# First step of a fused Perceiver block: where three weight sums, one key tile and some small operations are placed

## The diff under test

GpSimd no longer makes the four weight sums. VectorE makes `t1` after its split of weight 2, and the other three after its split of weight 4. The third image key tile goes into `pt_sb[7]` (at 204 KB) in place of `kb[2]` (at 60 KB), and VectorE adds its bias before it makes `q_thrice[0]`, not after. ScalarE squares key tile 1 before its split of weight 2, and takes the high part of key tile 1 and the values of tile 0 before it scales key tile 2. On VectorE the product that gives `qf` moves ahead of the split of weight 2. On GpSimd the norm of text key tile 0 (`key_norm(1, 0, 1)`) moves from behind the fifth block to behind the third.

```diff
--- before.py
+++ after.py
@@ -120,6 +120,10 @@
         xnt = kb[1]
         TA = 3 * P
 
+        def key_tile(g, j):
+
+            return pt_sb[7] if g == 0 and j == 2 else kb[KB_OF[j]]
+
         ln_x, ln_xt, q_sq = pt_sb[0], pt_sb[1], sb("q_sq", 202 * KB, [P, D])
         q_thrice = [sb(f"q_thrice{i}", at * KB, [P, NH, NST * HD]) for i, at in enumerate((104, 184))]
         qf, qn = sb("q_biased", 192 * KB, [P, D]), sb("q_normed", 174 * KB, [P, D])
@@ -550,16 +554,8 @@
                 key_norm(0, 0, 1)
                 eng.wait_ge(e_ahi, 1)
                 eng.tensor_tensor(pair_lo[:, :, :], keys, pair_hi[:, :, :].bitcast(F32), ALU.subtract).then_inc(e_ab, NPOS)
-                eng.wait_ge(e_w[2], 16)
-                eng.wait_ge(e_w[3], 16)
-                eng.tensor_tensor(t1[:, :, :], b12, b11, ALU.subtract).then_inc(e_tt, 1)
                 key_norm(0, 1, 1)
                 key_norm(0, 2, IMAGE_TILES[2][1])
-                eng.wait_ge(e_tt, 1)
-                eng.tensor_tensor(t2[:, :, :], b22, t1[:, :, :], ALU.subtract).then_inc(e_tt, 1)
-                eng.wait_ge(e_wlo, 3)
-                eng.wait_ge(e_tt, 2)
-                eng.tensor_tensor(b21, b21, t2[:, :, :], ALU.subtract).then_inc(e_tt, 1)
 
             def image_part():
                 eng.wait_ge(e_orows, 48)
@@ -569,10 +565,6 @@
                 for i in (1, 2):
                     eng.wait_ge(e_img, i)
                     eng.tensor_tensor(o_st[0][:, :], o_st[0][:, :], o_rows[:, i, :], ALU.add).then_inc(e_img, 1)
-
-            def last_weight_sum():
-                eng.wait_ge(e_wlo, 4)
-                eng.tensor_tensor(b12, b22, b12, ALU.subtract).then_inc(e_tt, 1)
 
             def step(eng, s, m, loop=False):
                 cur, nxt, _, _ = parts(s, loop)
@@ -667,19 +659,18 @@
                     split_first(1)
                     if s > 0:
                         key_norm(s + 1, 0, 1)
-                    if s == 0:
-                        last_weight_sum()
                 if nxt:
                     split(1, 2, sum_y[:, :, :], 2)
                 scale_codes(s * W_STEP - (W_FIRST * W_STEP - 1), (m + 1) % 2, loop)
                 if nxt:
                     split(1, 3, sum_x[:, :, :], 0)
+                    if s == 0:
+                        key_norm(1, 0, 1)
                     third_sum(1)
                     split(1, 4, sum_x[:, :, :], 3)
                     fourth_sum(1)
                     split(1, 5, sum_y[:, :, :], 4)
                     if s == 0:
-                        key_norm(1, 0, 1)
                         eng.wait_ge(e_wlo, 8)
                         eng.memset(p_tail, 0.0).then_inc(e_pz, 1)
                     split(1, 6, quarter(1, 1, 1), 0)
@@ -767,13 +758,13 @@
                 eng.wait_ge(e_kb, g * GT + j + 1)
                 if g or j:
                     eng.wait_ge(e_sq, g * GT + j)
-                eng.activation(squares[:, :], kb[KB_OF[j]][:, :], square, scale=D ** -0.5,
+                eng.activation(squares[:, :], key_tile(g, j)[:, :], square, scale=D ** -0.5,
                                accum_out=k_ss[:, j:j + 1]).then_inc(e_sq, n)
 
             def scale_keys(g, j, n):
 
                 eng.wait_ge(e_r, g * GT + j + 1)
-                eng.activation(kb[KB_OF[j]][:, :], kb[KB_OF[j]][:, :], copy, scale=k_r[:, j:j + 1]).then_inc(e_kn, n)
+                eng.activation(key_tile(g, j)[:, :], key_tile(g, j)[:, :], copy, scale=k_r[:, j:j + 1]).then_inc(e_kn, n)
 
             def keys_high(g, j, n):
 
@@ -798,14 +789,14 @@
                 for i in range(3, NROW):
                     store_row(i)
                 scale_keys(0, *IMAGE_TILES[0])
+                square_keys(0, *IMAGE_TILES[1])
                 split_weight(2)
-                square_keys(0, *IMAGE_TILES[1])
                 keys_high(0, *IMAGE_TILES[0])
                 square_keys(0, *IMAGE_TILES[2])
                 scale_keys(0, *IMAGE_TILES[1])
-                scale_keys(0, *IMAGE_TILES[2])
                 keys_high(0, *IMAGE_TILES[1])
                 values(0)
+                scale_keys(0, *IMAGE_TILES[2])
                 stack_queries(0, 0, DC)
                 eng.wait_ge(e_qh, 2)
                 eng.activation(q_thrice[1][:, :, :].rearrange("p h (r d) -> p h r d", r=NST),
@@ -1124,7 +1115,7 @@
                 def keys(j):
 
                     eng.wait_ge(e_kp, j + 1)
-                    eng.tensor_tensor(kb[j][:, :], ps_a[j % 2][:, :], k_bias[0][:, :], ALU.add).then_inc(e_kb, IMAGE_TILES[j][1])
+                    eng.tensor_tensor(key_tile(0, j)[:, :], ps_a[j % 2][:, :], k_bias[0][:, :], ALU.add).then_inc(e_kb, IMAGE_TILES[j][1])
 
                 eng.wait_ge(e_rowc, 1)
                 eng.wait_ge(e_qp, 1)
@@ -1136,18 +1127,28 @@
                 eng.wait_ge(e_rs, 2)
                 chain(eng.scalar_tensor_tensor(qn[:, :], qf[:, :], q_r, q_rows[:, 1, :], ALU.mult, ALU.mult))
                 keys(1)
+                keys(2)
                 eng.tensor_tensor(q_thrice[0][:, :, :].rearrange("p h (r d) -> p h r d", r=NST), by_stack(qn[:, :]),
                                   by_stack(q_rows[:, 2, :]), ALU.mult).then_inc(e_qh, 1)
                 eng.wait_ge(e_qh, 1)
-                keys(2)
                 keys_low(0, *IMAGE_TILES[0])
+                eng.tensor_tensor(qf[:, :], qn[:, :], q_rows[:, 3, :], ALU.mult).then_inc(e_qh, 1)
                 split_weight(2)
+                eng.wait_ge(e_w[2], 16)
+                eng.wait_ge(e_w[3], 16)
+                eng.tensor_tensor(t1[:, :, :], b12, b11, ALU.subtract).then_inc(e_tt, 1)
                 keys_low(0, *IMAGE_TILES[1])
-                eng.tensor_tensor(qf[:, :], qn[:, :], q_rows[:, 3, :], ALU.mult).then_inc(e_qh, 1)
                 queries_low(0, 0, DC)
                 keys_low(0, *IMAGE_TILES[2])
                 split_weight(3)
                 split_weight(4)
+                eng.wait_ge(e_tt, 1)
+                eng.tensor_tensor(t2[:, :, :], b22, t1[:, :, :], ALU.subtract).then_inc(e_tt, 1)
+                eng.wait_ge(e_wlo, 3)
+                eng.wait_ge(e_tt, 2)
+                eng.tensor_tensor(b21, b21, t2[:, :, :], ALU.subtract).then_inc(e_tt, 1)
+                eng.wait_ge(e_wlo, 4)
+                eng.tensor_tensor(b12, b22, b12, ALU.subtract).then_inc(e_tt, 1)
                 queries_low(1, 0, 2)
                 plain_keys(0)
                 queries_low(1, 2, DC)
@@ -1580,7 +1581,7 @@
                     eng.wait_ge(e_kn, j + 1)
                     if j:
                         eng.wait_ge(e_klo, j)
-                    transposes(ps_t, kb[j]).then_inc(e_kt, IMAGE_TILES[j][1])
+                    transposes(ps_t, key_tile(0, j)).then_inc(e_kt, IMAGE_TILES[j][1])
 
                 eng.wait_ge(e_wlo, 1)
                 for j in range(IT):
```

## The computation

```python
x = x + cross_attention(layernorm(x), ctx_2048, ...)   # 128 queries, 12544 keys, 16 heads of 32
x = x + self_attention(layernorm(x), ...)              # weights = codes * scales
x = x + experts(layernorm(x), ...)

# inside cross_attention: the first 257 keys are "image" keys
q     = rms_norm(linear(x, q_w, q_b), norm_q_w)
k_img = rms_norm(linear(ctx_img, k_img_w, k_img_b), norm_k_img_w)
v_img = linear(ctx_img, v_img_w, v_img_b)
k     = rms_norm(linear(ctx_txt, k_w, k_b), norm_k_w)
v     = linear(ctx_txt, v_w, v_b)
out   = attention(q, k, v) + attention(q, k_img, v_img)

def rms_norm(x, w, eps=1e-6):
    return x * rsqrt(mean(x * x, axis=-1) + eps) * w
```

## The kernel as it stood

| what | value |
|---|---|
| time, median of 3 runs | 1187.23 us (1186.8 to 1187.3) |
| time of the profiled execution | 1185.77 us |
| its span | 1184.0 us |
| TensorE matmul (PE) busy | 1149.0 us, 97% |
| VectorE (DVE) busy | 970.4 us, 82% |
| ScalarE (ACT) busy | 874.6 us, 74% |
| GpSimd (POOL) busy | 761.1 us, 64% |
| chain that ended last, PE's share | 91% |
| PE busy from 40 to 60 us | 19.46 us |
| PE busy from 60 to 66 us | 5.19 us |

### Its profile

The page is one execution under the profiler, slowest core; times in us unless marked ns, Lnnn a source line. Parts: engine busy times, 40 slices in busy tenths (PEclk is TensorE's granted clock), DMA queues, the critical chain, the costliest instruction groups (busy, mean ns, idle before and its releaser), DMA issues.

```text
span 1184.0 us, 26319 instructions
## 1 busy us (share of the span) xinstructions
PE 1149.0 (97%) x8794; PEld 948.5 (80%) x8794; DVE 970.4 (82%) x1601; ACT 874.6 (74%) x1890; POOL 761.1 (64%) x1064
## 2 busy tenths in 40 slices
PE   6899999999999999999999999999999879999998
PEld 4778888888888888888888888888887658588886
DVE  4778888888888888888888888888887878499997
ACT  5577777778777777777777777877777756387786
POOL 6998889888888888898888988888872200000000
PEclk9999999999999999999999999999999989899999
DMA  7135776666766667766677665677655899589990
GB/s 248 46 89 140 202 194 167 182 175 177 197 179 173 186 161 198 189 178 181 167 202 193 170 180 173 178 197 179 182 144 120 257 395 398 208 300 356 367 359 12
DMA packets 129327, 236.72 MB, mean 200 GB/s; under 512 B 15014, under 2 KB 42150, under 8 KB 128812
## 3 DMA queue, kind: packets, MB, share of 16 engines
q1 hardware_dynamic: 129196, 235.05, 67.1%
HBM read 140.87 MB, written 17.04 MB: 133 GB/s over the span
## 4 chain that ended last, share of the span: by engine, by line
PE 91%; DMA 2%; POOL 2%; SPq 2%; DVE 1%; ACT 1%; issue 1%; DVEq 0%; ACTq 0%; POOLq 0%
PE ps L1657 39%; PE ps L1521 19%; PE ps L1684 7%; PE ps L1714 7%; PE ps L1916 3%; PE ps L1919 3%; PE ps L1922 3%; DMA wo<-o_wt 1%; SPq L361 1%; PE ps L1937 1%; PE ps L1945 1%; PE ps L1941 1%; PE ps L1893 1%; PE ps L1832 1%; PE ps L1836 1%; PE ps L1829 1%
## 5 line engine op out<-in xcount | busy, mean ns | idle before, releaser
L1657 PE MATMUL ps<-w_text,cx_blocks 128*128 128x512 f32 x1974 | 488.2, 394 | 0.5 <-ACT v_first L827 0.5
L1657 PEld LDWEIGHTS ps<-w_text,cx_blocks 128*128 128x128 f32 x1974 | 366.9, 188 | 87.0 <-issue 9.4
L873 ACT ACTIVATE p<-ps,small 128x512 f32<-128x512 f32 (+2 forms) x400 | 272.2, 681 | 142.2 <-DVE small L1234 134.7
L1232 DVE TENSOR_REDUCE small<-ps 128x1 f32<-128x512 f32 (+2 forms) x384 | 258.8, 674 | 65.0 <-PE ps L1684 61.4
L1521 PE MATMUL ps<-ident,p 128*128 128x128 f32 x1584 | 207.9, 273 | 4.5 <-DVE pt L1226 2.3
L1521 PEld LDWEIGHTS ps<-ident,p 128*128 128x128 f32 x1584 | 184.1, 140 | 34.8 <-issue 7.4
L1234 DVE TENSOR_TENSOR small<-small 128x1 f32<-128x1 f32 x384 | 164.8, 429 | 13.2
L632 POOL TENSOR_TENSOR cx_blocks<-cx_sum,small 128x256 fp32r<-128x256 f32 x188 | 119.0, 633 | 87.7 <-PE ps L1657 74.0
L851 ACT ACTIVATE pt<-ps 128x512 f32<-128x512 f32 (+1 forms) x294 | 163.2, 590 | 10.8 <-PE ps L1521 10.4
L634 POOL TENSOR_TENSOR cx_blocks<-cx_sum,cx_blocks 128x256 fp32r<-128x256 f32 x188 | 147.1, 782 | 14.7
L1684 PE MATMUL ps<-k_stack,q_stack 96*128 96x512 f32 (+1 forms) x400 | 141.8, 434 | 0.7 <-DMA k_stack<-kt_hi 0.6
(11 more groups left out here) (259 smaller groups left out, 1904.5 us busy)
## 6 DMA issues: line engine op xcount, KB each, us to landing
expert<-experts SPq DMA_DIRECT2D x34, 1536.0 KB, 8.6
k_stack<-kt_hi SPq DMA_DIRECT2D x384, 128.0 KB, 2.5
cx<-ctx_t SPq DMA_DIRECT2D x48, 512.0 KB, 5.1
k_stack<-kt_lo SPq DMA_DIRECT2D x192, 128.0 KB, 2.5
codes<-codes SPq DMA_DIRECT2D x64, 256.0 KB, 3.2
code_scale<-code_scales SPq DMA_DIRECT2D x64, 256.0 KB, 4.1
scaled<-codes SPq DMA_DIRECT2D x64, 256.0 KB, 2.3
weight_q<-scaled SPq DMA_DIRECT2D x1, 4096.0 KB, 15.4
```

What stands on the lines that cost most here:

```text
L873: eng.activation(pb[:, lo:hi], score_bank(s, h)[:, lo:hi], exp, bias=(ngm if g == NG - 1 else nm[1 - par])[:, col:col + 1], accum_out=ls[1 ...
L1232: eng.tensor_reduce(ngm[:, h:h + 1], score_bank(s, h)[:, lo:hi], AX.X, ALU.max, negate=True).then_inc(e_gm, 1)
L1657: last = eng.matmul(ps_a[(p + i + 1) % 2][:, :], blk[:, i, a, c * P:(c + 1) * P], w_t[:, i, w, c * D:(c + 1) * D], start=(i in FRESH and c ...
```

## Expected

The prediction took TensorE to bound nearly the whole span. It gained 5.5 us by the first text product, lost 3.0 and regained 0.8 at step 1, about 3.3 us off: 1184.0 us, between 1180.8 and 1187.6.

## Measured

The kernel needs nearly the same time, 0.22% less.

The changed kernel takes 1184.05 us (median of 20 runs); the kernel before, run beside it, 1186.6 us (median of 20). The ratio is 0.9978, with a 95% interval of 0.9971 to 0.9986: faster by 0.22%, which is 2.6 us (1.7 to 3.4). Two of the 20 runs of the changed kernel took 2320.03 and 2597.11 us; they are in a slower state of the device, and the ratio leaves them out.

The account below looks back on a forecast made before the run.

Parts of the forecast that it names:

- what step 0 gains or loses reaches the end: Whole span: TensorE bounds nearly all of it, so time gained or lost in step 0 carries to the end.
- About 2.8 of the 3.24 us go: TensorE's wait before value product 0: the bias add of key tile 2, put ahead of q_thrice, removes about 2.8 us.
- should wait about 0.8 us, so 1.2 go: TensorE before key tile 1's transposes: with no weight sum ahead of the norm, 1.2 of 1.97 us go.
- If the clock holds, 1.5 us more: TensorE up to the first text product: a held clock gives 1.5 us more, 5.5 us in all.
- the second text key product waits for it, about 3 us: TensorE's text products: three sums on VectorE keep text key tile 0's bias add at about 50.8 us, costing about 3 us.
- case on the other side: VectorE's sums take 2 us or more each, TensorE's clock falls before the second text product: about 1189.5 us; slower by over 0.2%: 0.09.
- only about 1 us ahead: GpSimd, blocked sooner by the norm of text key tile 0, gets only about 1 us ahead.
- finishes that norm before ScalarE asks for it, which makes step 1 start some 0.8 us tighter: Start of step 1: GpSimd's norm of text key tile 0 is ready before ScalarE needs it, gaining some 0.8 us.
- The sum, 3.3 us off: Whole kernel: 5.5 us gained, 3.0 given back, 0.8 gained at step 1, about 3.3 us off.

## Afterwards

### Why the prediction was right, and where it wasn't

Main cause: before the change, TensorE stood idle in the start step (step 0) behind two operations on other engines, VectorE's bias add of image key tile 2 (3.24 us of wait) and GpSimd's norm of key tile 1 (1.97 us), and ran at 1.2 GHz for some 3 us behind them. The change puts the bias add first and takes the four weight sums off GpSimd. It leaves 0.51 and 0.34 us of the waits and no low clock, and the first text key product comes 6.07 us sooner. Then 3.86 us go back, because three of the four weight sums now stand on VectorE ahead of a bias add that TensorE needs. About 2.2 us remain when the scores start; the timed gain is 2.6 us (1.7 to 3.4), from 1186.6 to 1184.05 us. That the gain enters step 1 needed GpSimd too: before the change the chain of waits ran into step 1 over GpSimd's fourth weight sum, its blocks and the norm of text key tile 0, for which ScalarE waited 1.05 us, and without the sums GpSimd is 2.55 us ahead there. This last is read from the chain; no run tried it alone.

Neither part does it alone. With the bias add put back behind `q_thrice`, the kernel takes 1185.5 us (ratio 1.000 to the kernel before, 0.9987 to 1.0013; that one took 1185.74 us beside it); with the sums put back on GpSimd and the bias add early, 1186.69 us (1.001, 0.9999 to 1.0021). In the second, TensorE starts value product 0 as early as in the changed kernel and waits 5.00 us for the norm behind it. ScalarE's new order and the new place of VectorE's `qf` were not put back in a run of their own.

Point by point, as the prediction put it (all distances between the two traces are counted from the first image key product):

- "what step 0 gains or loses reaches the end": 2.12 us are left in step 1 and the timed gain is 2.6 us, so this fits. The pair of traces bears it out only in part: near 897 us of the span 0.90 us are left, and why is open.
- "About 2.8 of the 3.24 us go" before value product 0: 2.72 went. Right.
- The transposes of key tile 1 "should wait about 0.8 us, so 1.2 go": they wait 0.34, and 1.65 went, since GpSimd's small operations no longer queue behind a weight sum. Before the change, a one-column addition on GpSimd took 2.24 us and ended at 34.72, just after a split on VectorE that ended at 34.67. The Trainium skill, in "SBUF — State Buffer", section "Who interferes with whom", says that a VectorE instruction with two inputs in SBUF contends with a GpSimd instruction that reads SBUF, for ports that they share and that one of them holds as an exclusive lock. The trace agrees: the addition took 2.24 us where the same addition for key tile 2, right behind, took 0.19, and ended 0.05 us after the split.
- "If the clock holds, 1.5 us more" by the first text product: it held (1.00 from 36 to 40 us, 0.57 before), and what came beyond the two waits is 6.07 - 2.72 - 1.65 = 1.70 us. The size is 0.2 us off. In all 6.07, where 5.5 was forecast.
- The sums keep the bias add of text key tile 0 late and "the second text key product waits for it, about 3 us": the place is right, the size of the term is not. The wait is 2.00 us, and to it comes low clock (0.72 from 50 to 55 us), worth 1.6 us (7.30 us for 24 matmuls, 5.69 where the clock held), and 0.25 us for the break. The prediction had a fall of the clock there only in its case on the other side. Together 3.86 us, not 3.0. The wait is short because the add came 2.74 us sooner than before the change, and not 0.5 (50.8 for 51.28): VectorE's split of weight 4, ahead of it, hangs over ScalarE on TensorE's value products and started 6.06 us sooner, and the three sums took 4.2 of that. By the prediction's own figures the term would have been larger: the first text product would end near 47.8 us, and an add that starts at 50.8 and takes 0.69 lets the next one start near 51.6, 3.8 us later. That this is close to the 3.86 is chance, as it holds no low clock. With the three sums cut to one column both vanish: the 48 text matmuls take 11.17 us without a break, and the kernel 1181.13 us (0.9959, 0.9943 to 0.9975).
- GpSimd is "only about 1 us ahead": it is 2.55 us ahead at the start of step 1. That it "finishes that norm before ScalarE asks for it, which makes step 1 start some 0.8 us tighter": the second half of this failed. ScalarE's 1.05 us wait for the norm did go, and the gain grew from 2.21 us at the first scores to 3.14 at the first transposes of probabilities (63.45 to 59.18, less the 1.13 us by which the two traces are shifted), so by 0.93. But by the third slot of step 1 (a slot is a round of transposes, scores and twelve matmuls) it was 2.12 again. Of the lost microsecond 0.58 went in a wait for ScalarE's probabilities (1.16 us for 0.51 before), the rest between there and the third slot. The chain of waits shows what stands in its place there: twelve transfers into `k_stack`, issued 0.6 us apart after the last text product, which ScalarE waits for 1.86 us (0.24 before). That those transfers set the third slot is read from the chain, not tried in a run of its own; in the kernel whose three late sums work on one column, too, the third slot moved exactly as ScalarE's work behind them did (both 3.19 us sooner). And where the norm stands is not why: with it put back behind the fifth block (1183.7 us, ratio 0.999), ScalarE still doesn't wait for it. Its early place helps otherwise, by keeping GpSimd idle while VectorE makes the sums (2.00 us of wait in place of 2.77).
- The sum, 3.3 us off, lay above the measured 2.6 (within its interval of 1.7 to 3.4), and as a sum of 6.07 - 3.86 and nothing for step 1 it would have been 2.2. That the gain is over 0.2%, to which the prediction gave 0.63, isn't settled: the interval is 0.14% to 0.29%. That the time, 1184.0 us forecast and 1184.05 measured, fits better than this is chance: the kernel before has a median of 1186.6 us in the longer series, not 1187.23.

### What to carry to other kernels

An engine that waits for two things in a row gains little from one of them coming sooner: count the waits in order and see where the next one ends. Work moved off a loaded engine is free only where the new engine has nothing behind it that the bottleneck needs; put it behind that operation, or price its whole length at the place where it is put, and the clock that may fall behind the wait. And before calling an engine's row of work a schedule of its own, look at what its first operation waits for: here it hung, over ScalarE, on the very matmuls it seemed to limit.

### What the runs showed of the hardware

- A wait of 3.23 us on TensorE was followed by about 3 us at 1.2 GHz in one kernel (the one with the bias add put back). In the kernel before, a wait of 3.24 us at the same place was followed by matmuls at 2.4 GHz, and the clock fell only behind the next wait, of 1.97 us. Waits of 2.00, 2.77 and 5.00 us had low clock behind them (in the last the clock fell while TensorE still waited), 1.45 us had none. So the same wait may or may not cost low clock; where it did, it was worth 1.4 to 1.7 us (1.45 in the first case, counted over value product 0; 1.70 before the change; 1.61 behind the 2.00 us wait, 7.30 for 5.69 us).
- `q_thrice` on VectorE took 3.74 us beside GpSimd's low part of the first pair and a weight sum, 3.73 us beside the low part alone, and 2.05 us where it started 1.7 us later (counted from the first image key product). Waiting for a product and a 0.69 us bias add first made it 1.7 us shorter, so it ended no later than before. In each of these kernels it ended 1.61 us after GpSimd's low part did, whenever it had started: 30.28 for 28.67 us before the change, 28.21 for 26.60 with the bias add put back, 29.17 for 27.56 in the changed kernel.
- Behind a wait of 1.45 us, at full clock, the text products took 0.25 us more than in one row (5.73 and 5.69 us, for 11.17 us).
